# Moving prefix statistics, the sums of A1, the output factor and the first FFN input within an S5 block on eight cores

## The chip, the cores and the metric

The kernel runs on the 8 cores of one Trainium2 chip. Each core computes half of one of four sequences. A core has TensorE (PE, matrix products and transposes), VectorE (DVE), ScalarE (ACT), GpSimd (POOL) and SyncE (SP, which here issues the DMAs). The engines run side by side and wait for each other by semaphores only. The metric is the device time of the slowest core in microseconds (us); lower is better.

## The reference

One block: a layer norm with modulation, an S5 state space layer (a complex linear recurrence over the tokens), a gated residual, a second modulated norm, and a feed-forward network with GELU.

```python
mod = t @ Wm + bm
shift_a, scale_a, gate_a, shift_ff, scale_ff, gate_ff = jnp.split(mod, 6, axis=-1)
y_mod = _ln(y) * (1 + scale_a[:, None]) + shift_a[:, None]
a_y = _s5(y_mod, Lam_re, Lam_im, B_re, B_im, C_re, C_im, D_diag, log_step)
y = y + gate_a[:, None] * a_y
cond = t @ Wc + bc
scale_c, shift_c = jnp.split(cond, 2, axis=-1)
y_norm = _ln(y) * (1 + scale_c[:, None]) + shift_c[:, None]
y_mod = y_norm * (1 + scale_ff[:, None]) + shift_ff[:, None]
h = jax.nn.gelu(y_mod @ W1 + b1)
return y + gate_ff[:, None] * (h @ W2 + b2)
```

In `_s5`, dt = exp(log_step), Lam_bar = exp(Lam dt), B_bar = (Lam_bar - 1) / Lam times B, and the output is 2 Re(C x) + D u. There are 4 sequences of 1024 tokens, 512 channels, 128 states and 2048 hidden units, all in float32.

## The kernel before

Each core owns 512 tokens of a sequence in four tiles of 128. The second core of a sequence also needs the state that the first 512 tokens leave. Both cores get these tokens in reverse order as `prefix` and reduce them with a table of powers of Lam_bar; the first core's factor is zero. So there are two inputs to normalise, `prefix` and `x`.

The start of the kernel runs on all engines at once:

- SP loads `small` (biases, parameters, a unit matrix), the four tiles of `prefix`, the condition, the weights of the modulation A1, B, the four tiles of `x`, and so on, on one queue.
- DVE computes dt = exp(log_step) (lines 1045 to 1054), then RATE = re * dt and its clip and the squares and the reciprocal of |Lam|^2, INVERSE (1055 to 1061). Then come the statistics of the prefix (`first_stats`, `rsqrt`, `shifts`) and the normalising of its last two tiles, then the series of sine and cosine of 32 angles (1099 to 1113), the sums that make the scale A1 (`a1_sums`, written to `par`), the scan `decay` of the radius' powers, and the statistics of `x`.
- ACT computes RADIUS = exp(RATE) (831 to 833), normalises the first two prefix tiles, copies rows of A1, scales the transposed prefix by A1 (`pre_u`, 852), normalises two tiles of `x` into `y` (855), copies the rows of S1 (858), and scales the output tables by the factor GAIN (861, 862).
- POOL computes the angles of one step and of 32 angles (449 to 465), then from the series the angle tables `cos` and `sin` of 256 tokens by four products and two sums (468 to 473), then the output factor GAIN from the first angle, RADIUS and INVERSE (477 to 486), and later the sums of the tables and the low parts of W1.
- PE makes 56 transposes of the unit matrix, the transposes of the prefix (543, 629), the rows and columns of A1 (580, 588), the product of the prefix with B (550), the rows of S1 (570), and on through the own tokens to the FFN.

In the FFN each float32 product is made of three products of rounded parts: a weight or an input is split into a high part (`w1_hi`, by ACT) and a low part (`w1_lo`, by POOL; `w2_lo` and `h_lo`, by DVE). Line 718 and the lines 719, 727 are the first layer, 534 to 536 the second.

The order of the work on each engine is the order in which the code of its block is written; nothing is moved by a scheduler. A wait stands ahead of the instruction that needs it, and all that stands behind it on that engine waits too. `side` issues an instruction and counts it; `then` also waits until it is done, which a dependent step needs.

```python
            then(mul(sn, sn, sn))
            ts(grid[:, 2], sn, -2.0, 1.0, ALU.mult, ALU.add).then_inc(series_ready, 1)

            a1_sums(0)
            dve.wait_ge(radius_ready, 1)
            dve.wait_ge(ones_set, 1)
```

## Time and profile before

| what | value |
|---|---|
| time, median of 3 runs | 166.35 us (166.34 to 166.41) |
| time of the profiled execution | 166.41 us |
| its span on the slowest core (core 3) | 164.6 us; all cores 163.9 to 164.6 us |
| PE busy | 154.9 us, 94% of the span |
| DVE, ACT, POOL busy | 92.1, 71.1, 42.6 us |
| mean granted clock of TensorE, core 3 | 0.835 |

The span runs from the first to the last instruction of a core. Busy shares are means over stages with different limits, so they do not tell by themselves what a change in one stage is worth. In the rows below a time that stands first is the start in us from the span's start, and the second is the duration; what stands in brackets is the idle time of the engine ahead of the instruction and the work that ended it. "L980" is a helper's line (DVE's instruction with two tensors and a scalar), so the tile names tell the instructions apart. `bank` is PSUM; `u` stands for `u1`, `u2`, `u_hi` without their endings, and `w_hi` for `w1_hi` and `w2_hi`.

### The profile page before, as it was taken

Reading aid. Unit: us, or ns where it says so; the run is one execution under the profiler, and the core shown is the slowest. Engines: PE = TensorE matmul, PEld = TensorE weight load, DVE = VectorE, ACT = ScalarE, POOL = GpSimd, SP = SyncE. Lnnn points to the kernel's source line nnn. Section 1 sums busy time; section 2 is a strip of 40 time slices with the busy share of each in tenths; the row PEclk is TensorE's granted clock in tenths of the full one; section 3 lists DMA queues with packets and bytes.
Section 4 is the critical chain, followed back from the end, with each engine's and each line's share of the span. In section 5 each row is a group of like instructions: output and inputs, shape, how many; then the busy total and the mean of one; then the engine's idle time right before and its main releaser. Section 6 shows DMA issues by size and latency. Waiting matters only on the chain.

```text
span 164.6 us, 2321 instructions; the slowest of 8 cores (163.9 to 164.6 us)
## 1 busy us (share of the span) xinstructions
PE 154.9 (94%) x824; PEld 126.0 (77%) x824; DVE 92.1 (56%) x268; ACT 71.1 (43%) x154; POOL 42.6 (26%) x71
## 2 busy tenths in 40 slices
PE   3968899999999999999999999999999999999990
PEld 3966436688328998976999998888899899899970
DVE  2979982889577689996496276332131111442053
ACT  3475536887118675560546492432123222222210
POOL 2452933000600865333144330000000095000011
PEclk9999988888888888888888888888888888888887
DMA  6899999999999933950400000000000200021003
GB/s 115 251 304 316 328 355 329 312 291 337 354 315 350 285 81 92 332 153 19 109 0 4 0 0 0 0 0 4 0 0 1 64 4 0 0 91 39 0 0 127
DMA packets 6539, 22.07 MB, mean 134 GB/s; under 512 B 768, under 2 KB 2560, under 8 KB 4736
## 3 DMA queue, kind: packets, MB, share of 16 engines
q1 hardware_dynamic: 6384, 21.80, 42.7%
q10 hardware_dynamic: 144, 0.13, 0.2%
q8 instruction: 6, 0.10, 0.2%
q14 instruction: 5, 0.04, 0.1%
HBM read 20.87 MB, written 1.05 MB: 133 GB/s over the span
## 4 chain that ended last, share of the span: by engine, by line
PE 88%; DMA 4%; DVE 3%; SPq 1%; ACT 1%; issue 1%; ACTq 0%
PE bank L718 11%; PE bank L727 10%; PE bank L719 10%; PE bank L534 10%; PE bank L535 10%; PE bank L536 10%; PE bank L676 5%; PE bank L560 5%; PE bank L550 5%; DMA prefix<-h_prefix 4%; PE bank L604 3%; PE bank L570 1%; PE bank L639 1%; PE bank L683 1%; PE bank L671 1%; PE bank L543 1%
## 5 line engine op out<-in xcount | busy, mean ns | idle before, releaser
L968 DVE TENSOR_TENSOR h_lo<-bank,h_hi 128x256 fp32r<-128x256 f32 (+1 forms) x29 | 12.8, 442 | 51.6 <-ACT h_hi L797 51.6
L718 PE MATMUL bank<-u_hi,w_hi 128*128 128x256 f32 (+1 forms) x120 | 35.2, 320 | 0.3 <-ACT u_hi L803 0.3
L438 POOL TENSOR_TENSOR w_lo<-w_raw,w_hi 128x512 fp32r<-128x512 f32 x16 | 22.5, 1414 | 47.7 <-ACT w_hi L797 37.3
L719 PE MATMUL bank<-u_hi,w_lo 128*128 128x256 f32 (+1 forms) x120 | 34.3, 312 | 0.0
L718 PEld LDWEIGHTS bank<-u_hi,w_hi 128*128 128x128 f32 x120 | 26.3, 219 | 2.5 <-issue 1.0
L719 PEld LDWEIGHTS bank<-u_hi,w_lo 128*128 128x128 f32 x120 | 26.3, 219 | 1.6 <-issue 0.3
L535 PE MATMUL bank<-w_lo,h_hi 128*128 128x512 f32 x62 | 26.9, 434 | 0.0
L534 PE MATMUL bank<-w_hi,h_hi 128*128 128x512 f32 x62 | 26.9, 434 | 0.0
L797 ACT ACTIVATE h_hi<-bank 128x256 fp32r<-128x256 f32 (+1 forms) x29 | 11.6, 401 | 35.3 <-PE bank L536 35.2
L536 PE MATMUL bank<-w_hi,h_lo 128*128 128x512 f32 x62 | 26.8, 432 | 0.0
L932 ACT ACTIVATE bank<-bank,small 128x256 f32<-128x256 f32 (+1 forms) x30 | 13.9, 464 | 27.0 <-PE bank L727 26.2
L727 PE MATMUL bank<-u_lo,w_hi 128*128 128x256 f32 (+1 forms) x120 | 22.0, 313 | 0.0
L727 PEld LDWEIGHTS bank<-u_lo,w_hi 128*128 128x128 f32 x120 | 19.0, 220 | 0.4
L797 ACT ACTIVATE w_hi<-w_raw 128x512 fp32r<-128x512 f32 x32 | 18.4, 623 | 0.0
L536 PEld LDWEIGHTS bank<-w_hi,h_lo 128*128 128x128 f32 x62 | 13.6, 219 | 2.8
L534 PEld LDWEIGHTS bank<-w_hi,h_hi 128*128 128x128 f32 x62 | 13.6, 220 | 1.6
L535 PEld LDWEIGHTS bank<-w_lo,h_hi 128*128 128x128 f32 x62 | 13.5, 218 | 1.6
L968 DVE TENSOR_TENSOR w_lo<-w_raw,w_hi 128x512 fp32r<-128x512 f32 x16 | 11.5, 718 | 0.8
L617 PE MATMUL bank<-small 128*128 128x128 f32 x56 | 8.3, 323 | 2.7 <-DMA small<-h_small 2.7
L432 POOL TENSOR_TENSOR row_b<-ff_row,row_b 128x512 f32<-128x512 f32 x1 | 1.3, 1282 | 35.3 <-DMA ff_row<-ff_gate_row 35.3
L617 PEld LDWEIGHTS bank<-small 128*128 128x128 f32 x56 | 8.1, 171 | 2.7 <-DMA small<-h_small 2.7
L560 PE MATMUL bank<-u,b_raw 128*128 128x257 f32 (+1 forms) x32 | 9.5, 444 | 0.0
(171 smaller groups left out, 193.3 us busy)
## 6 DMA issues: line engine op xcount, KB each, us to landing
mod_w<-h_mod SPq DMA_DIRECT2D x7, 1024.0 KB, 20.2
w_raw<-h_w SPq DMA_DIRECT2D x7, 1024.0 KB, 19.2
prefix<-h_prefix SPq DMA_DIRECT2D x4, 256.0 KB, 4.7
x<-h_x SPq DMA_DIRECT2D x4, 256.0 KB, 11.8
w_raw<-h_w SPq DMA_DIRECT2D x2, 512.0 KB, 24.8
b_raw<-h_b SPq DMA_DIRECT2D x1, 512.0 KB, 10.2
c_nat<-h_c SPq DMA_DIRECT2D x1, 512.0 KB, 17.6
b_raw<-h_mod SPq DMA_DIRECT2D x1, 512.0 KB, 9.3
```

Of the source, the lines that this page charges most:

```text
L438: return nc.gpsimd.tensor_tensor(o, a, b, ALU.subtract)
L534: nc.tensor.matmul(dst, w_hi, v_hi, start=first, stop=False)
L535: nc.tensor.matmul(dst, w_hi, v_lo, start=False, stop=False)
L536: return nc.tensor.matmul(dst, w_lo, v_hi, start=False, stop=last)
L560: last = nc.tensor.matmul(bank[OWN_B[h][c]][:, 0:HTOK + extra], b_raw[:, k, c], u1_half(k, h, extra), start=(k == 0), stop=(k == KD - 1))
L617: nc.tensor.transpose(bank[A1_BANKS[0][1]][:, tile(n % KD)], unit, unit)
L718: nc.tensor.matmul(hidden(step), w1_hi[g][:, k, part], u_hi[:, k, tokens(step)], start=(j == 0), stop=False)
L719: nc.tensor.matmul(hidden(step), w1_lo[g][:, k, part], u_hi[:, k, tokens(step)], start=False, stop=False)
L727: last = nc.tensor.matmul(hidden(step), w1_hi[g][:, k, part], u_lo[:, k, tokens(step)], start=False, stop=(j == KD - 1))
L797: return nc.scalar.activation(o, a, ACT.Copy)
L932: nc.scalar.activation(hidden(step), hidden(step), ACT.Gelu_apprx_tanh, bias=small[:, SM_B1 + f:SM_B1 + f + 1]).then_inc(gelu_done, 1)
L968: return nc.vector.tensor_tensor(o, a, b, op)
```

## The change

Four moves and one hand-over:

- DVE starts the prefix statistics straight behind dt. RATE and its clip are now made by POOL, beside and behind the product for the angle. The squares of re and im, their sum and the reciprocal stand behind the normalising of the prefix and ahead of the series, with a semaphore of their own, `inverse_ready`, for which POOL waits.
- DVE's first `a1_sums(0)` stands inside the series, ahead of its last five instructions.
- POOL makes the output factor GAIN ahead of the angle tables, behind `series_ready`, `radius_ready` and `inverse_ready`. ACT's two products with that factor stand ahead of the normalising of `x` and the copy of the S1 rows.
- ACT's `ff_input(0)` and the first split of W2 stand ahead of the splits of W1's third and fourth piece.

```diff
--- before.py
+++ after.py
@@ -195,7 +195,8 @@
 
         pool_step, dve_step, act_step = sem("pool_step"), sem("dve_step"), sem("act_step")
         ones_set = sem("ones_set")
-        dt_ready, rate_clipped, radius_ready = (sem(n) for n in ("dt_ready", "rate_clipped", "radius_ready"))
+        dt_ready, rate_clipped, radius_ready, inverse_ready = (
+            sem(n) for n in ("dt_ready", "rate_clipped", "radius_ready", "inverse_ready"))
         turns_ready, series_ready, angle_tables_ready = (
             sem(n) for n in ("turns_ready", "series_ready", "angle_tables_ready"))
         near_table_ready, far_products_ready, prefix_table_ready, table_sums_ready = (
@@ -446,7 +447,9 @@
             pool.wait_ge(small_loaded, 16)
             pool.wait_ge(dt_ready, 1)
             angle, turn = c(4), float(np.float32(1 / (2 * np.pi)))
-            tt(angle, im, DT, ALU.mult)
+            side(mul(angle, im, DT))
+            then(mul(RATE, re, DT))
+            nc.gpsimd.tensor_scalar(RATE, RATE, -87.0, 88.0, ALU.max, ALU.min).then_inc(rate_clipped, 1)
             ts(c(5), angle, turn, ROUND)
             ts(c(5), c(5), ROUND, None, ALU.subtract)
             for part in TWO_PI_PARTS:
@@ -465,15 +468,8 @@
             add(turns, turns, whole).then_inc(turns_ready, 1)
 
             pool.wait_ge(series_ready, 1)
-            side(mul(as_grid(cos[:]), coarse(2), fine(2)))
-            side(mul(as_grid(part_c[:]), coarse(1), fine(1)))
-            side(mul(as_grid(sin[:]), coarse(1), fine(2)))
-            then(mul(as_grid(part_s[:]), coarse(2), fine(1)))
-            sub(cos[:], cos[:], part_c[:]).then_inc(angle_tables_ready, 1)
-            add(sin[:], sin[:], part_s[:]).then_inc(angle_tables_ready, 1)
-
-
             pool.wait_ge(radius_ready, 1)
+            pool.wait_ge(inverse_ready, 1)
             side(nc.gpsimd.tensor_scalar(c(11), first_cos, RADIUS, 1.0, ALU.mult, ALU.subtract))
             then(mul(c(12), first_sin, RADIUS))
             side(mul(c(13), c(11), re))
@@ -485,6 +481,12 @@
             side(nc.gpsimd.tensor_scalar(GAIN_RE, c(13), INVERSE, 2.0, ALU.mult, ALU.mult))
             nc.gpsimd.tensor_scalar(GAIN_IM, c(15), INVERSE, 2.0, ALU.mult, ALU.mult).then_inc(gain_ready, 1)
 
+            side(mul(as_grid(cos[:]), coarse(2), fine(2)))
+            side(mul(as_grid(part_c[:]), coarse(1), fine(1)))
+            side(mul(as_grid(sin[:]), coarse(1), fine(2)))
+            then(mul(as_grid(part_s[:]), coarse(2), fine(1)))
+            sub(cos[:], cos[:], part_c[:]).then_inc(angle_tables_ready, 1)
+            add(sin[:], sin[:], part_s[:]).then_inc(angle_tables_ready, 1)
 
             pool.wait_ge(near_table_ready, 2)
             side(nc.gpsimd.tensor_scalar(c(29), SPAN_C, 1.0, None, ALU.add, ALU.bypass))
@@ -850,16 +852,16 @@
                 act.wait_ge(pre_last_turned, k + 1)
                 act.wait_ge(a1_ready, k // 2 + 1)
                 scaled(pre_u[:, k], pre_bank(k)[:], param(A1, k)).then_inc(pre_u_ready, 1)
+            act.wait_ge(gain_ready, 1)
+            act.wait_ge(angle_tables_ready, 2)
+            scaled(part_c[:], sin[:], GAIN_IM).then_inc(gain_scaled, 1)
+            scaled(part_s[:], cos[:], GAIN_IM).then_inc(gain_scaled, 1)
             act.wait_ge(own_rstd_ready, 1)
             for i in X_ON_SCALAR:
                 normalize(y, x, i, i).then_inc(x_normed, 1)
             act.wait_ge(a1_cols_turned, 2)
             act.wait_ge(s1_rows_done, 1)
             copy(ff_rows[:], bank[S1_BANKS[0]][:]).then_inc(s1_rows_copied, 1)
-            act.wait_ge(gain_ready, 1)
-            act.wait_ge(angle_tables_ready, 2)
-            scaled(part_c[:], sin[:], GAIN_IM).then_inc(gain_scaled, 1)
-            scaled(part_s[:], cos[:], GAIN_IM).then_inc(gain_scaled, 1)
             act.wait_ge(near_table_ready, 2)
             for o, a in ((pre_c, pre_s), (pre_s, pre_c)):
                 scaled(o[:, half(1)], a[:, half(0)], SPAN_S).then_inc(far_products_ready, 1)
@@ -920,12 +922,11 @@
 
             act.wait_ge(ff_rows_done, 1)
             copy(ff_rows[:], bank[FF_ROW_BANK][:]).then_inc(ff_rows_copied, 1)
-            for f in range(W1_BEFORE_INPUT, GROUP):
-                split_w1(f)
-
             for f in range(W2_AHEAD):
                 split_w2(f)
             ff_input(0)
+            for f in range(W1_BEFORE_INPUT, GROUP):
+                split_w1(f)
             for step in range(STEPS):
                 act.wait_ge(hid_done, step + 1)
                 f = SCHEDULE[step][2]
@@ -1052,13 +1053,6 @@
             for term in EXP_TERMS[-3::-1]:
                 then(ts(f, f, STEP, term, ALU.mult, ALU.add))
             mul(DT, f, col_i[:, 0:1].bitcast(F32)).then_inc(dt_ready, 1)
-            side(mul(c(7), re, re))
-            side(mul(c(8), im, im))
-            dve.wait_ge(dt_ready, 1)
-            then(mul(RATE, re, DT))
-            ts(RATE, RATE, -87.0, 88.0, ALU.max, ALU.min).then_inc(rate_clipped, 1)
-            then(add(c(7), c(7), c(8)))
-            then(nc.vector.reciprocal(INVERSE, c(7)))
 
             def first_stats(tiles, loaded, a):
 
@@ -1094,6 +1088,10 @@
                 then(nc.vector.tensor_reduce(mcol[:, ks], parts, mybir.AxisListType.X, ALU.add))
                 stt(par[:, ks], mcol[:, ks], 1.0, small[:, ks], ALU.add, ALU.add).then_inc(a1_ready, 1)
 
+            side(mul(c(7), re, re))
+            then(mul(c(8), im, im))
+            then(add(c(7), c(7), c(8)))
+            nc.vector.reciprocal(INVERSE, c(7)).then_inc(inverse_ready, 1)
             dve.wait_ge(turns_ready, 1)
             turns, square, sn, cs = grid[:, 1], grid[:, 2], grid[:, 3], grid[:, 4]
             then(mul(square, turns, turns))
@@ -1105,14 +1103,13 @@
                 if n < len(SIN_TERMS) - 2:
                     dve.wait_ge(dve_step, steps[0] - 1)
                     side(stt(sn, sn, SIN_TERMS[-2 - n], square, ALU.add, ALU.mult))
-            settle()
+            a1_sums(0)
             side(ts(cs, cs, TWICE_COS_TERMS[0], None, ALU.add, ALU.bypass))
             then(stt(sn, sn, SIN_TERMS[0], turns, ALU.add, ALU.mult))
             side(mul(turns, cs, sn))
             then(mul(sn, sn, sn))
             ts(grid[:, 2], sn, -2.0, 1.0, ALU.mult, ALU.add).then_inc(series_ready, 1)
 
-            a1_sums(0)
             dve.wait_ge(radius_ready, 1)
             dve.wait_ge(ones_set, 1)
             side(nc.vector.tensor_tensor_scan(decay[:], RADIUS.to_broadcast([P, HTOK]),
```

DVE before, from the normalising of the prefix to the first statistics of `x`; `col` holds single columns such as RATE and INVERSE, `grid` the series, `par` the modulation A1:

```order
L983 TENSOR_SCALAR prefix<-prefix,moments,rstd 128x512 x2
L968 TENSOR_TENSOR grid<-grid 128x32
L983 TENSOR_SCALAR grid<-grid 128x32 x2
L980 SCALAR_TENSOR_TENSOR grid<-grid 128x32 x11
L983 TENSOR_SCALAR grid<-grid 128x32
L980 SCALAR_TENSOR_TENSOR grid<-grid 128x32
L968 TENSOR_TENSOR grid<-grid 128x32 x2
L983 TENSOR_SCALAR grid<-grid 128x32
L1094 TENSOR_REDUCE mcol<-bank 128x2
L980 SCALAR_TENSOR_TENSOR par<-mcol,small 128x2
L1118 SCALAR_TENSOR_TENSOR decay<-col,small,ones 128x256
L1094 TENSOR_REDUCE mcol<-bank 128x2
L980 SCALAR_TENSOR_TENSOR par<-mcol,small 128x2
```

DVE now, over the same place:

```order
L984 TENSOR_SCALAR prefix<-prefix,moments,rstd 128x512 x2
L969 TENSOR_TENSOR col<-small 128x1 x2
L969 TENSOR_TENSOR col<-col 128x1
L1094 RECIPROCAL col<-col 128x1
L969 TENSOR_TENSOR grid<-grid 128x32
L984 TENSOR_SCALAR grid<-grid 128x32 x2
L981 SCALAR_TENSOR_TENSOR grid<-grid 128x32 x11
L1088 TENSOR_REDUCE mcol<-bank 128x2
L981 SCALAR_TENSOR_TENSOR par<-mcol,small 128x2
L984 TENSOR_SCALAR grid<-grid 128x32
L981 SCALAR_TENSOR_TENSOR grid<-grid 128x32
L969 TENSOR_TENSOR grid<-grid 128x32 x2
L984 TENSOR_SCALAR grid<-grid 128x32
```

The squares, their sum and the reciprocal have come in ahead of the series, and the reduce with its `par` stands ahead of the series' last instructions.

POOL before, from the end of the 32 angles; the six instructions of 128x256 are the angle tables, the `col` instructions behind them the output factor:

```order
L435 TENSOR_TENSOR grid<-grid 128x32
L432 TENSOR_TENSOR cos<-grid 128x256
L432 TENSOR_TENSOR part_c<-grid 128x256
L432 TENSOR_TENSOR sin<-grid 128x256
L432 TENSOR_TENSOR part_s<-grid 128x256
L438 TENSOR_TENSOR cos<-cos,part_c 128x256
L435 TENSOR_TENSOR sin<-sin,part_s 128x256
L477 TENSOR_SCALAR col<-grid,col 128x1
L432 TENSOR_TENSOR col<-grid,col 128x1
L432 TENSOR_TENSOR col<-col,small 128x1 x4
L435 TENSOR_TENSOR col<-col 128x1
L438 TENSOR_TENSOR col<-col 128x1
```

POOL now, from the same place on:

```order
L436 TENSOR_TENSOR grid<-grid 128x32
L473 TENSOR_SCALAR col<-grid,col 128x1
L433 TENSOR_TENSOR col<-grid,col 128x1
L433 TENSOR_TENSOR col<-col,small 128x1 x4
L436 TENSOR_TENSOR col<-col 128x1
L439 TENSOR_TENSOR col<-col 128x1
L481 TENSOR_SCALAR col<-col 128x1
L482 TENSOR_SCALAR col<-col 128x1
L433 TENSOR_TENSOR cos<-grid 128x256
L433 TENSOR_TENSOR part_c<-grid 128x256
```

The factor's ten instructions have moved ahead of the six of the tables. Ahead of this place POOL has got two more, the product and the clip of RATE.

ACT before, from the scaled prefix to the scaled tables of the prefix (`ff_rows` is the copy of the S1 rows, `part_c` and `part_s` the products with the factor):

```order
L800 ACTIVATE pre_u<-bank,par 128x512 x4
L803 ACTIVATE y<-x,shift_ln,rstd 128x512 x2
L797 ACTIVATE ff_rows<-bank 128x512
L800 ACTIVATE part_c<-sin,col 128x256
L800 ACTIVATE part_s<-cos,col 128x256
L800 ACTIVATE pre_c<-pre_s,col 128x256
L800 ACTIVATE pre_s<-pre_c,col 128x256
```

ACT now:

```order
L802 ACTIVATE pre_u<-bank,par 128x512 x4
L802 ACTIVATE part_c<-sin,col 128x256
L802 ACTIVATE part_s<-cos,col 128x256
L805 ACTIVATE y<-x,shift_ln,rstd 128x512 x2
L799 ACTIVATE ff_rows<-bank 128x512
L802 ACTIVATE pre_c<-pre_s,col 128x256
L802 ACTIVATE pre_s<-pre_c,col 128x256
```

The two products with the factor have moved from behind the copy of the S1 rows to ahead of the normalising of `x` (`y<-x`).

ACT before, from the first two pieces of W1 to the first GELU (L932):

```order
L797 ACTIVATE w_hi<-w_raw 128x4x128 x2
L797 ACTIVATE ff_rows<-bank 128x512
L797 ACTIVATE w_hi<-w_raw 128x4x128 x2
L797 ACTIVATE w_hi<-w_raw 128x512
L803 ACTIVATE u_hi<-bank,par 128x256 x2
L803 ACTIVATE u<-bank,par 128x256 x2
L932 ACTIVATE bank<-bank,small 128x256
```

ACT now:

```order
L799 ACTIVATE w_hi<-w_raw 128x4x128 x2
L799 ACTIVATE ff_rows<-bank 128x512
L799 ACTIVATE w_hi<-w_raw 128x512
L805 ACTIVATE u_hi<-bank,par 128x256 x2
L805 ACTIVATE u<-bank,par 128x256 x2
L799 ACTIVATE w_hi<-w_raw 128x4x128 x2
L933 ACTIVATE bank<-bank,small 128x256
```

The two pieces of W1 (128x4x128) behind the copy of `ff_rows` now stand behind the FFN's first input (`u_hi`, `u`).

## Rows read from the trace of the kernel before

**Rows 1.** Spans and clock of the cores: core 3, the slowest

```profile
core 3: 164.6 us, clock 0.835
```

**Rows 2.** Waits of PE, core 3: total us, times, longest us

```profile
PE bank L550 <- ACT pre_u L800: 1.0, 1, 1.0
PE bank L718 <- ACT u_hi L803: 0.3, 1, 0.3
```

**Rows 3.** Chain that ended last, core 3, 0 to 18 us

```profile
2.56 6.18 DMA prefix<-h_prefix
8.77 0.70 DVE stats L1067
...
15.14 0.23 PE bank L588 x2
...
16.16 0.70 ACT pre_u L800
```

**Rows 4.** Timeline of DVE, core 3, 5.5 to 22.4 us

```profile
5.58 0.22 DVE L968 TENSOR_TENSOR col<-small 128x1 f32<-128x1 f32 x2
...
6.15 0.16 DVE L1061 RECIPROCAL col<-col 128x1 f32<-128x1 f32 x1
...
14.51 0.18 DVE L983 TENSOR_SCALAR grid<-grid 128x32 f32<-128x32 f32 x1
...
15.39 0.17 DVE L1094 TENSOR_REDUCE mcol<-bank 128x2 f32<-128x8 f32 x1
15.60 0.45 DVE L980 SCALAR_TENSOR_TENSOR par<-mcol,small 128x2 f32<-128x2 f32 x1
15.96 1.18 DVE L1118 TENSOR_TENSOR_SCAN decay<-col,small,ones 128x256 f32<-128x256 f32 x1
...
17.24 0.34 DVE L980 SCALAR_TENSOR_TENSOR par<-mcol,small 128x2 f32<-128x2 f32 x1
...
20.83 0.16 DVE L968 TENSOR_TENSOR newton<-rstd 128x4 f32<-128x4 f32 x1
...
22.22 0.16 DVE L980 SCALAR_TENSOR_TENSOR shift_ln<-moments,rstd 128x4 f32<-128x4 f32 x1
```

**Rows 5.** DMAs of the prefix tiles on core 1

```profile
DMA to landing us min/median/max: 2.8/4.7/5.7
```

**Rows 6.** Timeline of POOL, core 3, 15 to 22 us

```profile
15.40 0.62 POOL L432 TENSOR_TENSOR cos<-grid 128x256 f32<-128x256 f32 x1 [4.38 <-DVE grid L983]
...
16.56 1.00 POOL L432 TENSOR_TENSOR sin<-grid 128x256 f32<-128x256 f32 x1
...
18.90 0.73 POOL L435 TENSOR_TENSOR sin<-sin,part_s 128x256 f32<-128x256 f32 x1
19.60 0.32 POOL L477 TENSOR_SCALAR col<-grid,col 128x1 f32<-128x1 f32 x1
...
21.52 0.26 POOL L486 TENSOR_SCALAR col<-col 128x1 f32<-128x1 f32 x1
```

**Rows 7.** Timeline of ACT, core 3, 11 to 52 us

```profile
11.92 1.53 ACT L803 ACTIVATE prefix<-prefix,shift_ln,rstd 128x512 f32<-128x512 f32 x2 [1.03 <-DVE shift_ln L980]
...
22.42 1.52 ACT L803 ACTIVATE y<-x,shift_ln,rstd 128x512 f32<-128x512 f32 x2 [3.48 <-DVE shift_ln L980]
26.05 0.60 ACT L797 ACTIVATE ff_rows<-bank 128x512 f32<-128x512 f32 x1 [2.11 <-PE bank L570]
26.54 0.50 ACT L800 ACTIVATE part_c<-sin,col 128x256 f32<-128x256 f32 x1
...
51.27 1.02 ACT L803 ACTIVATE u_hi<-bank,par 128x256 fp32r<-128x256 f32 x2 [0.39 <-PE bank L683]
...
55.07 0.45 ACT L932 ACTIVATE bank<-bank,small 128x256 f32<-128x256 f32 x1 [1.87 <-PE bank L727]
```

**Rows 8.** Timeline of PE, core 3: the turn of the S1 rows

```profile
26.95 0.70 PE L594 MATMUL bank<-small,ff_rows 128*128 128x128 f32 x4
```

**Rows 9.** Stretches of core 3: engines' busy us, then granted clock, DMA share, GB/s

```profile
21.00:21.50 0.50, 0.50 (x3) 0.22 (x2) 0.41 (x3) 0.00 (x0) 0.40 (x3) 0.88 0.96 344
```

## The prediction

> **What bounds the kernel now.** I read the spans of the cores, the waits of PE, the chain that ended last, then the timelines of DVE, POOL, ACT and PE up to 28 us. The profiled run took 166.41 us; its slowest core, core 3, spans 164.6 us [rows 1], so 1.8 us lie outside the span. From its first product of the prefix (L550, which begins at 17.00) PE waits only once more, 0.3 us for `u_hi` [rows 2]. The rest, 164.6 - 17.0 = 147.6 us, is matmul after matmul. What moves that start moves the end by as much, as long as nobody comes late to PE afterwards. Other engines' busy time costs nothing.
>
> What sets 17.00 stands in the chain [rows 3] and DVE's rows [rows 4]: the last prefix tile is 6.18 us under way and lands at 8.74, its statistics start at 8.77, and from there a row of dependent steps leads to PE's transposes of A1 (15.14 + 0.23 = 15.37), to DVE's `par` (15.60, 0.45 us), to ACT's `pre_u` at 16.16 and to PE at 17.00.
>
> **The change part by part.**
>
> *Six small DVE instructions leave the place ahead of the prefix statistics.* They stand between 5.58 and 6.35 (the squares of re and im, RATE, its clip, the sum and the reciprocal; first and last in [rows 4]), so the statistics may begin some 0.7 us earlier. On core 3 this buys nothing: the fourth tile lands at 8.74 whatever DVE did before. On a core whose last tile lands earlier it is a gain: core 1's longest transfer takes 5.7 us [rows 5], 0.5 less. But the time is that of the slowest core, and that is the one with the late tile. I take 0.
>
> *RATE and its clip go to POOL*, behind dt. Small POOL instructions take 0.26 to 0.32 us [rows 6] against DVE's 0.16 to 0.22, and the product rides beside the angle's. I put ACT's exponential 0.5 us later. It had 1.03 us of idle time ahead of the next thing ACT does, the normalising of the prefix [rows 7]: hidden, 0.5 us to spare. POOL's angle chain also ends 0.5 us later, at 11.5 (POOL was idle 4.38 us before 15.40, so it ended at 11.02 [rows 6]); DVE asks for it after 13. Hidden; if both covers were gone, 0.5 us each at most.
>
> *The squares, their sum and the reciprocal now stand ahead of the series.* Four instructions, of which the two dependent steps cost 0.2 each: some 0.5 us. The loop of the series ended at 14.5 [rows 4], now at 15.0. A1's sums are placed right behind it and want PE at 15.37. So the reduce still starts at 15.39, with 0.35 us to spare, and this edit alone gives nothing: before, the series' tail also ended at 15.3, just in time. Below nothing it could cost 0.15 us, if the series ended at 15.5.
>
> *What does change is what runs beside `par`.* Before, the series was finished at 15.3, and POOL began its angle tables at 15.40, six products and sums of 128x256. `par` is a two-element instruction, yet it took 0.45 us and ended at 16.05; POOL's first product ended at 16.02. The second `par` took 0.34 and ended at 17.58, POOL's third product at 17.56. The scan between them took 1.18. The same kind of instruction with nothing beside it on POOL (`shift_ln`, also two inputs from SBUF) takes 0.16 [rows 4, 6]. So a DVE instruction with two tensors in SBUF waits until POOL's running table product is through. In the changed order POOL is asleep until the tail of the series is done (15.7 + 0.8 = 16.5), so `par` has 0.16: it ends at 15.76 instead of 16.05. This is the term of the sum: 0.45 - 0.16 = 0.29 us. Its bounds are 0 (if the 0.45 is its own) and 0.3. I take 0.29, as the coincidence of the ends is to 0.03 us, twice.
>
> The Trainium skill (VectorE: DVE Perf Modes, on two Vector instructions with no wait between them) says that an instruction with two SBUF tensors reads one through an interface that VectorE shares with GpSimd. By that rule, the trace agrees (0.45 and 0.34 against 0.16), and it also speaks against this change, as the tables are moved, not removed.
>
> *The tables come later, and over other work.* POOL now makes the output factor first. It took from 19.60 to 21.78, 2.18 us, and the tables 4.2 (3.85 without what the scan took of the third) [rows 6]. From 16.6 that is 18.8 for the factor, or 19.1 if DVE's scan holds its first instruction; then tables until 22.6 to 23.0 instead of 19.63. They lie over DVE's inverse root of the own statistics, whose eight two-input instructions begin at 20.83 and follow each other by 0.2; they ended with `shift_ln` at 22.38 [rows 4]. One DVE instruction gets through per POOL instruction of 0.6 to 0.7. So some three or four of the eight pass before 23.0, and the others need 0.2 each: `shift_ln` ends at 23.6 to 24.0, 1.2 to 1.6 us late. ACT's two products of the factor (0.5 each) end at 23.6 to 23.9, in the same cover. ACT then normalises in 1.52 and is free at 25.2 to 25.5. It must copy the S1 rows at 26.05 - 0.29 = 25.76 [rows 7], and PE, which took the turn of those rows at 26.95 [rows 8] though the copy was done at 26.65, leaves another 0.16 after 0.14 for the hand-over. Hidden, with 0.4 us to spare. DVE's own two tiles are asked for by PE at 25.6 and are there at 24.5 and 25.0. The first term stays.
>
> *First FFN input ahead of W1's third and fourth piece.* ACT waited 0.39 us for PE's transposes of y before that input [rows 7], so the pieces were not in its way: gain 0. After it they fit: ACT stood idle 1.9 us before the first GELU, two pieces need 1.1; and POOL's lower part waits for `u_lo`, which comes at 54.0, just as before. Cost 0, or at most the 0.2 us that ACT has left there.
>
> **The sum.** 166.41 - 0.29 = 166.12 for the profiled execution; from the median of the runs, 166.35, it is 166.06. I forecast 166.1 us. A small unknown is PE's granted clock, which on this core falls from 1.00 (2.4 GHz) to 0.81 shortly after 21 us [rows 9]: if the fall keeps its place while the work moves up by 0.29, 0.29 x 0.19 = 0.06 us are won; if it comes with the faster cores' start, some 0.5 us sooner on this one, 0.1 us is lost. Both ends are in the range.
>
> What a measurement can tell from no change is about 0.2%, 0.33 us: faster is below 166.02, slower above 166.68. The forecast lies just inside "the same".
>
> **The rivals.**
> - *The early statistics pay too.* If in the timed runs the slowest core is not held by its last tile, or that tile comes in the 5.7 us of core 1, then up to 0.5 us more goes: 166.12 - 0.5 = 165.6, and 165.8 where only part of it is had. For it: four instructions of the chain on such a core are DVE's. Against it: the runs without a profile lie within 0.07 us of the profiled one, so they have the same late core.
> - *Nothing.* `par` keeps its 0.45, or the sum of A1 comes 0.3 us late behind the four moved instructions: 166.35. Against it, the ends that coincide with POOL's.
> - *Slower: own statistics starved by the tables.* The place is ACT's normalising of x behind `shift_ln` and behind the factor's products. It decides from `shift_ln` later than 24.36 (22.38, plus the 2.11 us from ACT's end at 23.94 to 26.05, less 0.29, plus 0.16). If POOL's tables end at 23.5 and all eight follow behind them, it comes at 25.1, PE waits 0.7, and the kernel takes 166.12 + 0.7 = 166.8. The row for it is the scan, which lost 0.5 us to one product; against it, tables that end by 23.0.
> - *It doesn't do what it says:* the FFN input ahead of the W1 pieces is such a part, at 0 in every case.
>
> **How the numbers follow.** The forecast has 0.53, and its own spread is 165.95 to 166.2: a quarter of it lies below 166.02. Early statistics 0.25, nearly all faster. Nothing 0.13, the same. Starved 0.09, slower. So faster 0.13 + 0.24 = 0.37, the same 0.40 + 0.13 + 0.01 = 0.54, slower 0.09. The range is 165.75 to 166.45: it leaves out the slow case and the far half of the early one.
>
> **What the changed profile would show.** First `par` at 15.4 to 15.6 with some 0.16 us, POOL idle until 16.5, PE's L550 at 16.7 on the slowest core, which still waits for the prefix. The x normalisation on ACT at about 23.9 instead of 22.42, DVE's root with single steps of 0.5 to 0.7 us inside it, and PE without a wait between 17 and 51 us. ACT still waiting for PE before `u_hi`. It is wrong if `par` stays at 0.45, if L550 moves by the statistics on every core, or if PE shows a wait at the turn of the S1 rows.

## The result, and the profile of the changed kernel

| | before | changed |
|---|---|---|
| median of 18 runs | 166.36 us | 165.81 us |
| lowest and highest | 165.88 and 166.67 | 165.49 and 166.21 |
| ratio to before, 95% interval | | 0.9973 (0.9964 to 0.9982) |
| profiled execution, slowest span | 166.41, 164.6 us | 165.65, 163.8 us |

The kernel is 0.27% faster, 0.45 us by the ratio and 0.55 us by the medians. The forecast was 166.1 and "the same" within 0.2%; the range, 165.75 to 166.45, held the time 0.06 us above its lower end. Nearly all of the ratio's interval lies beyond 0.2%, and 165.81 lies below the 166.02 at which the prediction began to say "faster", a side to which it gave 0.37. In some runs a part of the cores kept the full granted clock (the one of 165.49 us here); the ratios leave disturbed runs out, and the mean spans below use only runs in which all eight cores had the lower mean clock.

In this profile the slowest core is core 0, one of three at 163.8 us. Its waits of PE (total us, times, longest), against [rows 2]:

```profile
PE bank L619 <- DMA small<-h_small: 3.5, 1, 3.5
PE bank L552 <- ACT pre_u L802: 0.7, 1, 0.7
PE bank L545 <- DVE prefix L984: 0.7, 1, 0.7
PE bank L720 <- ACT u_hi L805: 0.3, 1, 0.3
```

The wait ahead of the prefix product (L552, formerly L550) is 0.7 us and no longer 1.0, and it is 0.7 on all eight cores. All other waits are of the old kind, and there is none between that product and `u_hi`.

DVE's timeline of the same core, from A1's sums on (start, duration; in brackets the idle time ahead and what ended it), against [rows 4]:

```profile
15.19 0.17 DVE L1088 TENSOR_REDUCE mcol<-bank 128x2 f32<-128x8 f32 x1 [0.35 <-PE bank L590]
15.39 0.16 DVE L981 SCALAR_TENSOR_TENSOR par<-mcol,small 128x2 f32<-128x2 f32 x1
...
16.19 0.74 DVE L1115 TENSOR_TENSOR_SCAN decay<-col,small,ones 128x256 f32<-128x256 f32 x1
...
20.04 0.62 DVE L984 TENSOR_SCALAR newton<-moments 128x4 f32<-128x4 f32 x1
20.69 0.54 DVE L984 TENSOR_SCALAR rstd<-newton 128x4 int32<-128x4 int32 x1
21.27 0.16 DVE L969 TENSOR_TENSOR newton<-rstd 128x4 f32<-128x4 f32 x1
21.46 0.58 DVE L969 TENSOR_TENSOR newton<-newton 128x4 f32<-128x4 f32 x1
22.07 0.65 DVE L981 SCALAR_TENSOR_TENSOR newton<-newton 128x4 f32<-128x4 f32 x1
...
23.55 0.16 DVE L981 SCALAR_TENSOR_TENSOR shift_ln<-moments,rstd 128x4 f32<-128x4 f32 x1
```

`par` takes 0.16 us where it took 0.45, and the scan 0.74 where it took 1.18. The loss has moved to the inverse root of the statistics of `x`: four of its steps take 0.54 to 0.65 us. POOL's timeline shows beside what, against [rows 6]:

```profile
16.38 0.67 POOL L473 TENSOR_SCALAR col<-grid,col 128x1 f32<-128x1 f32 x1 [3.68 <-DVE grid L984]
...
18.86 0.62 POOL L433 TENSOR_TENSOR cos<-grid 128x256 f32<-128x256 f32 x1
...
21.99 0.71 POOL L436 TENSOR_TENSOR sin<-sin,part_s 128x256 f32<-128x256 f32 x1
```

POOL sleeps until 16.38, and its tables run from 18.86 to 22.70, over the slow steps of the root. Its own first instruction takes 0.67 instead of 0.32 us, beside DVE's scan (16.19 to 16.93): the loss goes in both directions.

ACT's timeline, against [rows 7]:

```profile
11.80 0.29 ACT L802 ACTIVATE col<-col,col_i 128x1 f32<-128x1 f32 x1
12.00 1.50 ACT L805 ACTIVATE prefix<-prefix,shift_ln,rstd 128x512 f32<-128x512 f32 x2
...
15.67 1.26 ACT L802 ACTIVATE pre_u<-bank,par 128x512 f32<-128x512 f32 x2 [0.88 <-PE bank L631]
...
22.80 0.51 ACT L802 ACTIVATE part_c<-sin,col 128x256 f32<-128x256 f32 x1 [4.23 <-POOL sin L436]
...
23.74 1.52 ACT L805 ACTIVATE y<-x,shift_ln,rstd 128x512 f32<-128x512 f32 x2
25.50 0.60 ACT L799 ACTIVATE ff_rows<-bank 128x512 f32<-128x512 f32 x1 [0.24 <-PE bank L572]
...
50.73 1.02 ACT L805 ACTIVATE u_hi<-bank,par 128x256 fp32r<-128x256 f32 x2 [1.43 <-PE bank L685]
```

The first two rows show ACT's exponential of RATE run up to the normalising of the prefix, where ACT used to wait for `shift_ln`. The third is new in kind: `pre_u` used to wait for DVE's `par`, now it waits for PE's own transposes of the last prefix tile (L631). The copy of the S1 rows still waits for PE, but by 0.24 us instead of 2.11. And the idle time ahead of `u_hi` grew from 0.39 to 1.43 us: the pieces of W1 were moved out of time in which ACT had nothing else to do.

One thing differs between the two profiles that is no effect of the change: which core is last. On core 3, which was last at 164.6 us before, the tiles came early this time:

```profile
core 0: 163.8 us, clock 0.836
...
core 3: 162.7 us, clock 0.836
```

The early parts of cores 3 and 0 in the changed kernel, by DVE's timelines:

```profile
5.83 2.47 DVE L1061 BATCH_NORM_STATS2 stats<-prefix 128x6 f32<-128x512 f32 x4
```

```profile
6.36 1.87 DVE L1061 BATCH_NORM_STATS2 stats<-prefix 128x6 f32<-128x512 f32 x3
8.51 0.69 DVE L1061 BATCH_NORM_STATS2 stats<-prefix 128x6 f32<-128x512 f32 x1 [0.28 <-DMA prefix<-h_prefix]
```

On core 3 the four statistics run through; on core 0 `small` landed late and the last tile held the fourth by 0.28 us. The profile of the kernel before holds the same lesson. On core 7 the statistics ran through as well, and yet its prefix product began at 17.10, later than the 17.00 of core 3:

```profile
7.06 2.47 DVE L1067 BATCH_NORM_STATS2 stats<-prefix 128x6 f32<-128x512 f32 x4
```

```profile
17.10 2.38 PE L550 MATMUL bank<-pre_u,b_raw 128*128 128x512 f32 x5 [0.98 <-ACT pre_u L800]
```

In that profile only core 3 shows a wait for a tile (0.54 us). The four statistics of the other cores take 2.47 to 2.52 us together, and 2.72 on core 2. Which core gets the late transfer changes from one execution to the next, and so does the core that is last.

### The profile page after: what moved, and what is told of

Same layout as the page of the kernel before. It is cut to its first block, busy times and chain, and to the rows that moved or that the text cites. A ratio compares the mean times of both kernels' runs of the same rounds, so it can differ in the third digit from the quotient of the medians.

```text
span 163.8 us, 2321 instructions; the slowest of 8 cores (162.7 to 163.8 us)
## 1 busy us (share of the span) xinstructions
PE 154.6 (94%) x824; PEld 125.8 (77%) x824; DVE 92.7 (57%) x266; ACT 71.0 (43%) x154; POOL 43.4 (26%) x73
## 4 chain that ended last, share of the span: by engine, by line
PE 89%; DMA 4%; DVE 3%; SPq 1%; ACT 1%; issue 1%; ACTq 0%
PE bank L720 11%; PE bank L729 10%; PE bank L721 10%; PE bank L536 10%; PE bank L537 10%; PE bank L538 10%; PE bank L678 5%; PE bank L562 5%; PE bank L552 5%; DMA prefix<-h_prefix 4%; PE bank L606 3%; PE bank L572 1%; PE bank L641 1%; PE bank L685 1%; PE bank L673 1%; PE bank L545 1%
```

## The experiments

For effects of 0.1 us the time of the slowest core is a noisy measure. Each run also gives the span of every core, so I add the mean span over cores and runs. The kernel before ran beside each group of experiments: 164.13 us in the mean in the first group and 164.14 in the second. The changed kernel's 163.58 is from its own runs, in neither group. From the spread over cores and runs a mean is good to about 0.04 us, differences between chips apart; the one of "W1's pieces first" rests on two runs and is good to 0.09, the one of "prefix on two queues" on five.

| kernel | mean span | median time | ratio to before (95%) |
|---|---|---|---|
| before | 164.13 | 166.32 | |
| changed | 163.58 | 165.81 | 0.9973 (0.9964 to 0.9982) |
| before, A1's sums inside the series | 163.84 | 165.99 | 0.9987 (0.9972 to 1.0002) |
| before, statistics early | 164.09 | 166.20 | 0.9993 (0.9984 to 1.0003) |
| changed, A1's sums behind the series | 164.06 | 166.19 | 0.9993 (0.9982 to 1.0004) |
| changed, a POOL product beside `par` | 163.95 | 166.20 | 0.9989 (0.9980 to 0.9998) |
| changed, tables first on POOL | 163.71 | 165.85 | 0.9973 (0.9962 to 0.9983) |
| changed, W1's pieces first | 163.51 | 165.69 | 0.9958 (0.9942 to 0.9974) |
| changed, tables 1.4 us later | 164.30 | 166.57 | 1.0017 (1.0005 to 1.0028) |
| changed, prefix on two queues | 164.81 | 166.98 | 1.0044 (1.0029 to 1.0060) |

**One edit alone: A1's sums inside the series.**

```diff
@@ kernel before @@
-            settle()
+            a1_sums(0)
             side(ts(cs, cs, TWICE_COS_TERMS[0], None, ALU.add, ALU.bypass))
...
-            a1_sums(0)
             dve.wait_ge(radius_ready, 1)
```

> The kernel before, with one edit: the first sums of A1 stand ahead of the last five instructions of the series. Theory 1 (two terms: par freed from POOL's table products, 0.29 us, and earlier prefix statistics, some 0.25 us): par takes 0.16 us instead of 0.45, PE's wait ahead of the prefix product falls from 1.0 to 0.7 us on every core, the time falls by 0.3 us to 166.05. Theory 2 (all of the 0.55 us is from the earlier statistics, and par's end is made up by another wait): par may be shorter, but PE's wait stays at 1.0 and the time at 166.35.

The mean span fell by 0.29 us, the time by 0.33, though the ratio's interval just includes 1. PE's wait on its slowest core and DVE's row:

```profile
PE bank L550 <- ACT pre_u L800: 0.7, 1, 0.7
```

```profile
15.54 0.16 DVE L980 SCALAR_TENSOR_TENSOR par<-mcol,small 128x2 f32<-128x2 f32 x1
```

The wait is 0.7 us on all eight cores, and from the first prefix transpose to the prefix product each of them takes 4.22 or 4.23 us, against 4.49 to 4.52 before. So this single edit gives the first term at its full size, without anything of the new order on POOL. It does so because `par` comes before `series_ready`, and POOL sleeps until then. Theory 2 is out.

**One edit alone: the statistics straight behind dt.**

```diff
@@ kernel before, DVE @@
-            side(mul(c(7), re, re))
-            side(mul(c(8), im, im))
-            dve.wait_ge(dt_ready, 1)
-            then(mul(RATE, re, DT))
-            ts(RATE, RATE, -87.0, 88.0, ALU.max, ALU.min).then_inc(rate_clipped, 1)
-            then(add(c(7), c(7), c(8)))
-            then(nc.vector.reciprocal(INVERSE, c(7)))
...
             a1_sums(1)
+            side(mul(c(7), re, re))
+            then(mul(c(8), im, im))
+            then(add(c(7), c(7), c(8)))
+            nc.vector.reciprocal(INVERSE, c(7)).then_inc(inverse_ready, 1)
@@ POOL, behind the angle @@
+            then(mul(RATE, re, DT))
+            nc.gpsimd.tensor_scalar(RATE, RATE, -87.0, 88.0, ALU.max, ALU.min).then_inc(rate_clipped, 1)
```

> The kernel before, with one edit: RATE and its clip on POOL and the squares and the reciprocal behind the second sums of A1, so that the prefix statistics stand straight behind dt; series, tables and sums stay in their old order. Theory 1: par keeps 0.45 us, PE's wait ahead of the prefix product stays at 1.0; the statistics begin 0.7 us earlier and then wait for the third or fourth prefix tile on most cores; the time falls by 0.2 to 0.3 us, to 166.1. Theory 2: 165.8. A third theory (the slowest core is always held by its last tile, as the prediction had it): 166.35.

The mean span fell by 0.04 us only, the time by 0.12 with an interval that holds 1. The trace shows a part of the reason. Core 2 had its tiles early (its transposes began at 11.69), and there DVE had to wait for POOL. DVE's and POOL's timelines of core 2:

```profile
10.89 0.99 DVE L987 TENSOR_SCALAR prefix<-prefix,moments,rstd 128x512 f32<-128x512 f32 x2
12.31 0.19 DVE L972 TENSOR_TENSOR grid<-grid 128x32 f32<-128x32 f32 x1 [0.43 <-POOL grid L436]
...
15.03 0.61 DVE L984 SCALAR_TENSOR_TENSOR par<-mcol,small 128x2 f32<-128x2 f32 x1
```

```profile
11.04 0.90 POOL L427 TENSOR_SCALAR grid<-grid,col 128x32 f32<-128x32 f32 x1
12.02 0.25 POOL L436 TENSOR_TENSOR grid<-grid 128x32 f32<-128x32 f32 x1
```

POOL's angle chain is later by RATE and its clip, and one of its last steps takes 0.90 instead of 0.37 us, beside DVE's normalising of the prefix. So the series ends later, and so does `par`, which stands behind it: from the first prefix transpose to the prefix product this core took 4.90 us, and core 7, with the same wait, 4.82; the other six took the 4.5 us of before. That is 0.09 us in the mean over the eight cores. Why not more of the earlier statistics is left in the mean span stays open. This run also differs from the changed kernel in one place: the squares, their sum and the reciprocal stand behind the second A1 sums and not ahead of the series, so DVE asks for POOL's angles some 0.5 us sooner. With them ahead of the series no core waits for POOL, neither in the changed kernel nor in the next run.

**Two edits undone or held against each other.** A1's sums behind the series again:

```diff
@@ changed kernel @@
-            a1_sums(0)
+            settle()
             side(ts(cs, cs, TWICE_COS_TERMS[0], None, ALU.add, ALU.bypass))
...
+            a1_sums(0)
```

> The changed kernel with the first sums of A1 put back behind the series. Theory 1: the series now has four instructions more ahead of it, so it ends at about 0.5 us behind PE's turn of A1, the reduce starts that much later than in the changed kernel, par itself stays near 0.16 to 0.2 us because POOL makes the small output factor first; PE's wait ahead of the prefix product is 1.1 to 1.2 us, and the time 165.8 + 0.45 = 166.25. Theory 2: no loss, 165.8.

The mean span is 0.48 us above that of the changed kernel. On its core 4:

```profile
PE bank L552 <- ACT pre_u L802: 1.0, 1, 1.0
```

```profile
15.50 0.18 DVE L984 TENSOR_SCALAR grid<-grid 128x32 f32<-128x32 f32 x1
15.59 0.16 DVE L1088 TENSOR_REDUCE mcol<-bank 128x2 f32<-128x8 f32 x1
15.78 0.18 DVE L981 SCALAR_TENSOR_TENSOR par<-mcol,small 128x2 f32<-128x2 f32 x1
```

`par` is short (POOL makes the small factor beside it), but it is late, because the reduce starts as the series ends and not when PE is ready. On the other cores PE's wait is 1.1 us. Early statistics, RATE on POOL and the factor ahead of the tables are together worth 0.07 us of mean span without this edit.

Together: the A1 edit alone 0.29, the early statistics alone 0.04, the whole change 0.55. So 0.26 us come with the rest of the change, once the A1 edit is in. The mean spans alone do not say which part of the rest it is. The traces point to the early statistics: the stretch from the first prefix transpose to the product is 4.22 us with the A1 edit alone and 4.22 in the changed kernel, but the first prefix transpose begins at 11.99 in the mean over the eight cores of the changed kernel, and at 12.26 before and 12.32 with the A1 edit alone. Each is one execution, but the profiles of all seven kernels of the table with early statistics, the one on two queues left out, have it at 11.89 to 12.16.

**A POOL product beside `par`.**

```diff
@@ changed kernel, POOL @@
+            pool.wait_ge(a1_cols_turned, 1)
+            wide = out_c[:].rearrange("p (a b) -> p a b", a=2)
+            then(mul(wide, ones[:].unsqueeze(1).to_broadcast([P, 2, P]), ones[:].unsqueeze(1).to_broadcast([P, 2, P])))
             pool.wait_ge(series_ready, 1)
```

> The changed kernel with one product of 128x256 more on POOL (its result is not used), which starts when PE's first turn of A1 is done, so that it runs beside the first par as the angle tables did before the change. Theory 1: par waits for it and takes 0.4 to 0.45 us, PE's wait ahead of the prefix product goes back from 0.7 to 1.0 us, the time rises by 0.29 us to 166.1. Rival (the long par of before had another cause): par stays at 0.16 us and the time at 165.8.

The mean span rose by 0.37 us, the time by 0.39. DVE and POOL of its slowest core, and PE's wait:

```profile
15.40 0.47 DVE L984 SCALAR_TENSOR_TENSOR par<-mcol,small 128x2 f32<-128x2 f32 x1
```

```profile
15.25 0.61 POOL L433 TENSOR_TENSOR out_c<-ones 128x256 f32<-128x256 f32 x1 [3.58 <-PE bank L593]
```

```profile
PE bank L555 <- ACT pre_u L805: 1.0, 1, 1.0
```

The product ends at 15.86 and `par` at 15.87. On all eight cores `par` takes 0.47 us and the stretch up to the prefix product 4.52 to 4.54 us instead of 4.22. This is the cause of the long `par` of before, shown by putting it back: a product on POOL that has nothing to do with `par` but to run beside it costs 0.31 us on `par` and at least as much in the end. The 0.08 us beyond the predicted 0.29 are within what the groups' means leave open.

**Tables first on POOL, ACT's order as changed.**

```diff
@@ changed kernel, POOL: the six instructions of the angle tables @@
             pool.wait_ge(series_ready, 1)
+            side(mul(as_grid(cos[:]), coarse(2), fine(2)))
...
+            add(sin[:], sin[:], part_s[:]).then_inc(angle_tables_ready, 1)
             pool.wait_ge(radius_ready, 1)
```

> The changed kernel with the angle tables again ahead of the output factor on POOL (ACT's order stays the changed one). Theory 1: the tables run from 16.4 to 20.5 beside the scan and the second par, the scan takes 1.2 us instead of 0.74 and the rsqrt of x is free; but neither is on PE's path, so the time stays at 165.8. Rival (the tables beside the rsqrt cost something in the changed kernel): 0.1 to 0.3 us faster than the changed kernel.

The time is that of the changed kernel (165.85), `par` 0.16 us, the wait 0.7. The mean span is 0.13 us higher. I don't read an effect of this edit into it: the first prefix transpose, ahead of all that the edit touches, began 0.13 us later too in the mean over the cores of its profile. On core 0 the root's steps were short again but for the first two (0.41 and 0.25 us), `shift_ln` ended 6.0 us behind the start of the prefix product instead of 7.2, and nothing came of it: this part of the change is off PE's path.

**W1's pieces ahead of the first FFN input.**

```diff
@@ changed kernel, ACT @@
+            for f in range(W1_BEFORE_INPUT, GROUP):
+                split_w1(f)
             for f in range(W2_AHEAD):
                 split_w2(f)
             ff_input(0)
-            for f in range(W1_BEFORE_INPUT, GROUP):
-                split_w1(f)
```

> The changed kernel with W1's third and fourth piece again ahead of the first FFN input on ACT. Theory 1: ACT waits for PE's transposes of y either way (0.4 us left), PE's wait for u_hi stays 0.3 us, the time stays at 165.8. Rival: the pieces were in the way on some core, 0.1 to 0.2 us slower than the changed kernel.

165.69 us: not slower than the changed kernel, but on a weaker footing than the others, since its ratio rests on three runs. Its ACT row on core 0:

```profile
50.83 1.02 ACT L805 ACTIVATE u_hi<-bank,par 128x256 fp32r<-128x256 f32 x2 [0.40 <-PE bank L685]
```

ACT waits for PE's transposes of y with the pieces ahead of it too. PE's wait for `u_hi` is 0.3 us in both kernels.

**Tables later.** How much room did the later tables leave?

```diff
@@ changed kernel, POOL, ahead of the tables @@
+            wide = out_c[:].rearrange("p (a b) -> p a b", a=2)
+            for _ in range(2):
+                then(mul(wide, ones[:].unsqueeze(1).to_broadcast([P, 2, P]), ones[:].unsqueeze(1).to_broadcast([P, 2, P])))
             side(mul(as_grid(cos[:]), coarse(2), fine(2)))
```

> The changed kernel with two products of 128x256 more on POOL ahead of the angle tables (results not used), 1.2 to 1.4 us. It tests the room that the later tables left: in the changed kernel's profile ACT waits for the tables until 22.80, normalises x until 25.26 and has 0.24 us before the S1 rows come, and PE leaves another 0.16. Theory 1: the tables end 1.3 us later, ACT's copy of the S1 rows is 1.05 us late, PE waits some 0.9 us at the turn of the S1 rows, the time is 165.8 + 0.9 = 166.7. Rival (the order on ACT has more room than that): no wait of PE, 165.8.

The mean span rose by 0.72 us, and the kernel became slower than before. PE's timeline on core 0, and ACT's:

```profile
24.88 1.27 PE L644 MATMUL bank<-small,y 128*128 128x128 f32 x8
26.58 0.75 PE L599 MATMUL bank<-small,ff_rows 128*128 128x128 f32 x4 [0.42 <-ACT ff_rows L802]
```

```profile
23.72 0.51 ACT L805 ACTIVATE part_c<-sin,col 128x256 f32<-128x256 f32 x1 [5.64 <-POOL sin L436]
...
25.95 0.57 ACT L802 ACTIVATE ff_rows<-bank 128x512 f32<-128x512 f32 x1
```

ACT copies the S1 rows without any idle time, and PE waits at their turn: from one start to the next 1.70 us instead of 1.10 in the changed kernel (25.31 to 26.41), 0.60 lost. The slower rival of the prediction is a real place. Some 1.4 us more on POOL reach it; the 0.9 us that I expected were too much. Counted from the start of the prefix product, ACT's copy of the S1 rows came 0.93 us later than in the changed kernel and PE's turn of them 0.65; what absorbed the rest is not shown.

**Prefix tiles on two queues.**

```diff
@@ changed kernel @@
-            for i in range(TILES):
+            for i in range(HTILES):
                 sp.dma_start(prefix[:, i], prefix_in[i]).then_inc(prefix_loaded[i], 16)
@@ ACT, at the start @@
+            for i in range(HTILES, TILES):
+                act.dma_start(prefix[:, i], prefix_in[i]).then_inc(prefix_loaded[i], 16)
             act.wait_ge(small_loaded, 16)
```

> The changed kernel with the third and fourth prefix tile issued by ACT's queue at the kernel's start instead of SP's third and fourth place. Theory 1: on most cores the statistics now wait for a tile (0.2 to 0.9 us in the profile); tiles issued 0.9 to 1.8 us earlier land 0.3 to 0.9 us earlier, the statistics run without a wait, the time falls by 0.2 to 0.4 us to 165.5, with core spans closer together. Rival (bandwidth, not issue, sets the landing, and small comes later for the company): 165.8 or up to 0.3 us slower.

Slower than before by 0.44%. The DMA rows of core 4 (KB each, median us from issue to landing):

```profile
prefix<-h_prefix ACTq DMA_DIRECT2D x2, 256.0 KB, 4.9
prefix<-h_prefix SPq DMA_DIRECT2D x2, 256.0 KB, 6.7
```

The two tiles on SP's queue are under way longer (in the changed kernel the median of a core's four tiles is 4.7 to 4.9 us), and PE's wait for `small`, which the first DVE steps need too, is 3.3 to 4.9 us over the cores instead of 2.7 to 3.5. The last prefix statistics ended at 10.03 us in the mean over the cores instead of 8.89. So the earlier issue bought nothing, as the rival had it; that a shared bandwidth sets the landing fits this, but is not shown.

**Four kernels on a chip with more clock.** The last group ran on a chip on which most cores kept the full granted clock, those of before too; there the kernel before takes 150.6 us. The ratios compare like with like, but the changed kernel was not in the group, so each of them says less about it.

```diff
@@ changed kernel @@
-BEFORE_DATA = 56
+BEFORE_DATA = 50
```

> The changed kernel with 50 instead of 56 transposes of the unit matrix ahead of the prefix. Theory (the slowest core of a run is one with a late prefix tile, on which PE waits 0.2 to 1.6 us for DVE after these transposes): the mean over the cores falls a little where PE does not wait, the time stays at 165.8, at best 165.7. Rival (the transposes hold PE up on the slowest core too): 0.3 us or more faster than the changed kernel.

0.6% slower than before (1.0058, 1.0040 to 1.0076). Both theories were wrong. Core 4 of its profile, stretch by stretch (engines' busy us, then granted clock, DMA share, GB/s), and PE's timeline:

```profile
11.00:13.00 2.00, 0.94 (x8) 0.95 (x8) 1.86 (x10) 1.94 (x4) 0.84 (x3) 0.93 0.94 312
13.00:15.00 2.00, 2.00 (x18) 0.60 (x16) 1.54 (x13) 0.45 (x2) 0.00 (x0) 0.50 0.93 314
```

```profile
12.06 1.32 PE L545 MATMUL bank<-small,prefix 128*128 128x128 f32 x8 [1.96 <-DVE prefix L984]
13.31 1.94 PE L582 MATMUL bank<-mod_w,cond 128*32 128x256 f32 x16
```

PE ran out of unit transposes and waited 1.96 us for the prefix; shortly after, the granted clock fell from 1.00 (2.4 GHz) to 0.50 (1.2 GHz), the rows of A1 took 1.94 us instead of 1.07, and the stretch to the prefix product 5.80 instead of 4.22. Over all runs of this group, 8 of 46 cores at full clock had a mean clock of 0.990 or less with 50 transposes, and none of 188 of the kernel before. The 56 transposes are no waste. They are no full protection either. In the profile of "W1's pieces first" core 6 waited still longer, behind 56, and the same rows took 1.78 us:

```profile
12.62 1.94 PE L545 MATMUL bank<-small,prefix 128*128 128x128 f32 x8 [2.06 <-DVE prefix L985]
14.49 1.78 PE L582 MATMUL bank<-mod_w,cond 128*32 128x256 f32 x16
```

The small steps of DVE back in the order of before, the A1 edit kept:

```diff
@@ changed kernel, DVE, behind dt @@
+            side(mul(c(7), re, re))
+            side(mul(c(8), im, im))
+            dve.wait_ge(dt_ready, 1)
+            then(mul(RATE, re, DT))
+            ts(RATE, RATE, -87.0, 88.0, ALU.max, ALU.min).then_inc(rate_clipped, 1)
+            then(add(c(7), c(7), c(8)))
+            nc.vector.reciprocal(INVERSE, c(7)).then_inc(inverse_ready, 1)
@@ POOL: the lines of RATE and its clip gone; DVE: the four lines behind the normalising gone @@
```

> The changed kernel with the six small DVE instructions (squares, RATE, clip, sum, reciprocal) back ahead of the prefix statistics and RATE off POOL. Theory: early statistics alone gained almost nothing (0.04 us in the mean over cores) because POOL's angle chain and the series came late behind them; together with A1's sums ahead of the series' tail they are worth the 0.26 us by which the changed kernel beats the one with the A1 edit alone; without them par keeps 0.16 us, PE's wait ahead of the prefix product stays at 0.7, the time is 166.05. Rival (the rest of the gain came from the other edits): 165.8.

0.9987 (0.9977 to 0.9998): 0.2 us faster than before with `par` freed and the statistics late, the wait 0.7. It agrees with the first experiment on what the A1 edit is worth. Its first prefix transposes began at 12.36 us in the mean over the cores, late as in the kernel before. Whether the early statistics add 0.26 us there is open, for want of the changed kernel beside it.

Then a try at a faster version:

```diff
@@ changed kernel, PE @@
-            for n in range(2):
-                a1_rows(n)
+            a1_rows(0)
...
+            a1_rows(1)
             pe.wait_ge(b_loaded, 16)
-            for k in range(KD):
+            pre_b_products(0)
+            a1_turn(1)
+            for k in range(1, KD):
                 pre_b_products(k)
@@ ACT: copy_a1(1) behind the second pre_u; DVE: a1_sums(1) between the second and third statistics of x @@
```

> The changed kernel, and on PE the rows of A1's second half behind the transposes of the last prefix tile and their turn behind the first two products of the prefix; ACT copies these rows behind the second pre_u, DVE sums them between the second and the third statistics of x. In the changed kernel every core takes 4.22 us from the first prefix transpose to the prefix product, bound by PE's row of work, of which the second half of A1's rows is 0.5. Theory: that stretch falls to 3.85 us, as DVE's series loop then ends it, and the time to 165.45. Rival (the copy and sums of the second half now hold up the third pre_u or the statistics of x): PE waits inside the prefix products or at the turn of the S1 rows, 165.8 or more.

0.9990 (0.9976 to 1.0004), no better than the kernel above it. The first transpose to the prefix product took 3.93 instead of 4.22 us (4.29 on core 1), but the turn of A1's second half, a quarter of a microsecond of PE's work, now stands behind that mark. From the product to the end the cores took 132.1 to 132.4 us, against 131.7 to 132.0 in the run with the small steps back: the gain was lost again behind the mark, and more than the turn explains.

The same kernel with fewer warm-up transposes:

```diff
-        BEFORE_DATA = 56
+        BEFORE_DATA = 50
```

> The kernel of the third run with 50 instead of 56 transposes of the unit matrix. Theory: as that run, 165.45, or 0.1 less. Rival: the transposes bind on the slowest core, 0.3 less.

1.0017 (0.9983 to 1.0051), with one core of its profile at a wait of 2.3 us ahead of the prefix and a mean clock of 0.989: the fault of the fewer transposes again. No version was shown to beat the changed kernel, which did not run beside these last four.

## Why the prediction was right, and where it was not

- *`par` waits for POOL's table product, 0.29 us.* Right, in cause and in size. The edit alone moved the mean span by 0.29, and the product put back beside `par` took 0.37. One detail was not seen: with a short `par`, `pre_u` waits for PE's transposes of the last tile, so a yet shorter `par` would bring nothing. On core 0 the two ends lie 0.04 us apart (`par` at 15.55, the transposes at 15.59); that this limit left room for the 0.29 us was luck.
- *The early statistics, "I take 0".* This step failed. The time lies 0.3 us under the forecast, and the rest of the change, the A1 edit apart, is worth 0.26 us of mean span; that this is the early statistics' doing is read from the first prefix transpose, which begins 0.27 us earlier in the mean over the cores, and no run beside the changed kernel isolates it. It was the rival with a chance of 0.25, at half of its size, and only the half kept the time inside the range. The reason given was that the slowest core is the one with the late tile, and that the runs lie so close that they have the same late core. The profile after shows core 3 as the earliest core of all, and in the profile before core 7, without a late tile, began its prefix product 0.10 us behind core 3. Which core is late changes from execution to execution, while the slowest of eight is nearly the same each time; that looked like one constant core. On a core whose statistics run without a wait for a tile that part of the path is DVE's, and this part got shorter.
- *RATE on POOL "hidden".* Right for PE's path, but not with "0.5 us to spare" on ACT. On core 0 the exponential ended at 12.09, 0.41 us behind `shift_ln` (11.68), where it used to end 0.99 ahead of it; the 1.03 us of idle time were those of core 3, whose statistics had waited for a tile, and most other cores had 0.44 to 0.47. PE did not feel it: it takes the tiles that ACT normalises 2.00 us behind its first prefix transpose, as before (1.99). For the series it held with the four instructions ahead of the series; without them and with early tiles POOL's chain came 0.43 us late.
- *The four instructions ahead of the series cost nothing, 0.35 us to spare.* Right: the reduce still waited 0.35 us for PE on core 0 and at least 0.32 on every other core. With the A1 sums behind the series, where these instructions do delay them, the kernel is 0.48 us of mean span slower.
- *The tables over the root of x.* Right in size: `shift_ln` was forecast 1.2 to 1.6 us late. Against the start of the prefix product it ended at 7.2 us instead of 5.4. That is 1.8 late by this mark, or 1.5 with the mark's forecast move of 0.29 taken out. It was wrong in a detail: I took the steps with one tensor input as free, and two of them took 0.62 and 0.54 us.
- *The slower rival (starved statistics).* It didn't happen, but on core 0 0.24 us of ACT's idle time is all that was left, where core 3 of before had 2.11, and 1.4 us more on POOL made the kernel slower than before.
- *The FFN input ahead of W1's pieces, 0.* Right: the idle time was only moved.
- *PE's clock, -0.06 to +0.1.* From the prefix product to the end the cores took 147.1 to 147.6 us in the profile after and 147.2 to 147.6 before. No loss to be seen.

## What to carry to other kernels

An instruction of two elements can cost 0.45 us: when a short DVE instruction on the critical path is longer than its like, look at what POOL runs at that moment, and compare the two ends. Price an edit together with its neighbours: here earlier statistics were worth 0.04 us alone, while the A1 edit alone left 0.26 us to the rest of the change. When the metric is the slowest of several cores, read the early stretch of every core in more than one execution before you call a core the slow one.

## What the runs showed of the hardware

- DVE and POOL hold each other up in both directions. A 128x256 product on POOL (0.6 us) kept a two-element DVE instruction until its own end (0.47 against 0.16). A DVE scan of 0.74 us stretched a one-column POOL instruction from 0.32 to 0.67, and the normalising of 128x512 stretched a POOL instruction of 32 columns from 0.37 to 0.90. DVE instructions with a single tensor of four columns in SBUF were held too (0.62 and 0.54 against 0.17).
- The Trainium skill (GPSIMD Engine Reference, Key points) says that GpSimd shares its SBUF interfaces with VectorE, with contention for instructions in a two-port mode or with two SBUF inputs. The trace agrees: with the two-input `par`, and if the short single-input steps ran in such a mode, with those as well, which no run here shows directly.
- PE's granted clock fell to 0.50 after a wait of 1.96 us behind 50 transposes, and also after one of 2.06 us behind 56 (core 6 of "W1's pieces first"). Core 3 of the kernel before waited as well, behind 56 transposes and for less (its row of the waits of PE):

```profile
PE bank L543 <- DVE prefix L983: 1.5, 1, 1.5
```

Its clock did not fall behind that wait (the stretch has the columns of [rows 9], granted clock third from the end):

```profile
13.00:15.00 2.00, 2.00 (x27) 1.25 (x25) 1.93 (x17) 1.21 (x3) 0.00 (x0) 1.00 0.97 323
```

- Issuing two of the four prefix tiles from ACT's queue brought no statistics forward, and the small load in front came later (PE waited 3.3 to 4.9 us for it instead of 2.7 to 3.5).
